# A two-batch attention and feed-forward layer: weighted values and denominators issued for four key blocks at a time

**Trace summary.** The page is one execution under the profiler, slowest core; times in us unless marked ns, Lnnn a source line. Parts: engine busy times, 40 slices in busy tenths (PEclk is TensorE's granted clock), DMA queues, the critical chain, the costliest instruction groups (busy, mean ns, idle before and its releaser), DMA issues.

```text
span 3455.7 us, 58204 instructions; the slowest of 8 cores (3432.0 to 3455.7 us)
## 1 busy us (share of the span) xinstructions
PE 2788.7 (81%) x20972; PEld 1069.3 (31%) x20972; DVE 788.8 (23%) x1025; ACT 2375.8 (69%) x3117; POOL 80.3 (2%) x95
## 2 busy tenths in 40 slices
PE   4787777789858888888888888888888888886878
PEld 2343333333332222222222222222222222222333
DVE  2323333323640110110101101101011011014664
ACT  2332222214449999999999999999999999994232
POOL 2000000000011000000000000000000000001110
PEclk9898888877969999999999999999999999998989
DMA  9534333353030010010000001001001003003111
GB/s 196 166 110 125 98 98 98 104 116 102 39 109 1 1 56 1 1 48 9 1 22 35 1 1 56 1 1 56 1 1 56 1 1 50 1 1 49 49 49 49
DMA packets 70419, 169.74 MB, mean 49 GB/s; under 512 B 6018, under 2 KB 43010, under 8 KB 65924
## 3 DMA queue, kind: packets, MB, share of 16 engines
q1 hardware_dynamic: 59492, 144.99, 13.3%
q0 software_dynamic: 10656, 21.04, 4.0%
HBM read 131.21 MB, written 55.84 MB: 54 GB/s over the span
## 4 chain that ended last, share of the span: by engine, by line
PE 53%; ACT 23%; issue 13%; DVE 7%; DMA 2%; ACTq 1%; DVEq 0%; SPq 0%
ACT PT L933 22%; PE PS L688 12%; PE PS L706 9%; PE PS L556 8%; PE PS L570 7%; PE PS L715 5%; PE PS L614 3%; DVE bst L316 2%; DVE MI L406 2%; PE PS L790 2%; PE PS L757 2%; PE PS L807 2%; PE PS L815 2%; PE PS L538 1%; DMA XS<-x_all 1%
## 5 line engine op out<-in xcount | busy, mean ns | idle before, releaser
L933 ACT ACTIVATE PT<-PS 128x820 bf16<-128x820 f32 x2560 | 1986.5, 852 | 145.2 <-PE PS L688 142.7
L688 PE MATMUL PS<-QT,KT 64*128 64x410 bf16 x5120 | 886.1, 340 | 346.4 <-ACT PT L933 269.5
L706 PE MATMUL PS<-PT,VP 128*64 128x410 bf16 x5120 | 690.2, 349 | 1.0 <-ACT PT L933 0.4
L688 PEld LDWEIGHTS PS<-QT,KT 64*128 64x128 bf16 x5120 | 282.7, 93 | 870.8 <-issue 870.5
L715 PE MATMUL PS<-PT,eg 128*1 128x410 bf16 x5120 | 441.1, 335 | 0.0
L427 DVE COPY MI<-PS 128x410 f32<-128x410 f32 x40 | 23.4, 585 | 1618.1 <-PE PS L715 1618.1
L556 PE MATMUL PS<-XT,KT 128*128 128x512 bf16 (+1 forms) x1344 | 292.0, 378 | 1.6 <-ACT QT L871 1.6
L706 PEld LDWEIGHTS PS<-PT,VP 128*64 128x64 bf16 x5120 | 181.0, 108 | 243.3 <-issue 243.3
L715 PEld LDWEIGHTS PS<-PT,eg 128*1 128x1 bf16 x5120 | 114.3, 79 | 420.4 <-issue 420.4
L570 PE MATMUL PS<-VP,XT 128*128 128x512 bf16 x1024 | 231.1, 388 | 0.0
L538 PE MATMUL PS<-id,XN 128*128 128x128 bf16 x512 | 58.8, 301 | 175.3 <-DVE XN L344 169.0
(11 more groups left out here) (96 smaller groups left out, 1250.6 us busy)
## 6 DMA issues: line engine op xcount, KB each, us to landing
XS<-x_all SPq DMA_DIRECT2D x16, 2048.0 KB, 14.0
kT_d<-VP SPq DMA_DIRECT2D x16, 1024.0 KB, 4.4
vP_d<-ST SPq DMA_DIRECT2D x16, 1024.0 KB, 6.7
KT<-kT_d SPq DMA_DIRECT2D x8, 2048.0 KB, 10.5
VP<-vP_d SPq DMA_DIRECT2D x8, 2048.0 KB, 15.9
XS<-x_all SPq DMA_DIRECT2D x16, 512.0 KB, 11.2
y<-XS SPq DMA_DIRECT2D x16, 512.0 KB, 2.6
xT_d<-XT SPq DMA_DIRECT2D x5, 1024.0 KB, 12.0
```

The lines of the kernel that those rows point to most:

```text
L688: i = e.matmul(bank(2 * (n % 2) + h)[:, 0:CW], KT[r:r + 64, k0:k0 + 128], QT[r:r + 64, q0:q0 + CW], start=True, stop=True, tile_position=( ...
L706: e.matmul(bank(4)[64 * h:64 * h + 64, 0:CW], VP[:, v0:v0 + 64], PT[:, p0:p0 + CW], start=(j == 0), stop=(j == NJ - 1), tile_position=(0, ...
L933: e.activation(out=PT[:, 2 * CW * slot:2 * CW * (slot + 1)].rearrange("p (h t) -> p h t", h=2), in_=bank(2 * (n % 2), 2).rearrange("p (h t ...
```

**Starting point.**

| what | before |
|---|---|
| runs | 3461.18, 3509.64, 3553.10 us, median 3509.64 |
| profiled execution | 3457.27 us, span 3455.7 us on the slowest core |
| cores of that execution | 3432.0 to 3455.7 us, mean granted clock 0.944 to 0.955 |
| TensorE matmul busy | 2788.7 us (81%) |
| ScalarE busy | 2375.8 us (69%) |
| VectorE busy | 788.8 us (23%) |
| exponentials, L933 | 2560, 1986.5 us busy, 145.2 us idle before them |
| scores, L688 | 5120 matmuls, 886.1 us |
| weighted values, L706 | 5120 matmuls, 690.2 us |
| denominators, L715 | 5120 matmuls, 441.1 us |

**Task.**

```python
def attn(x):                      # x is layer-normed
    v = x @ w_v + b_v
    wq, wk = split(x @ w_wqk + b_wqk)          # windows of 64
    wattn = softmax(wq @ wk.T * SCALE + w_bias)
    wout = wattn @ wv
    q, k = split(x @ w_qk + b_qk)              # all 8192 keys
    dots = q @ k.T + g_bias                    # g_bias depends on the key only
    attn = softmax(dots)
    out = attn @ v
    return (wout + out) @ w_out + b_out

def ffn(x):
    x_prev = shift(x, 1)
    xr = mu_r * x + (1 - mu_r) * x_prev
    xk = mu_k * x + (1 - mu_k) * x_prev
    return sigmoid(xr @ W_r.T) * (relu(xk @ W_k.T) ** 2 @ W_v.T)

x = x + attn(layernorm(x))
x = x + ffn(layernorm(x))
```

**Change tried.** TensorE issues weighted values and denominators once for four key blocks, after the second of two steps of scores, instead of once for two blocks. Scores are still issued for two blocks at a time, the denominators of a four-block group make two matmuls for each of the four rows, and the semaphore s_pv counts groups of four, so every wait on it is halved. The spreading of the denominators comes one step later.

```diff
--- before.py
+++ after.py
@@ -252,7 +252,7 @@
             e.wait_ge(s_wpv, NWU)
             for p in range(1, NP):
                 if p > 1:
-                    e.wait_ge(s_pv, 160 * (p - 1))
+                    e.wait_ge(s_pv, 80 * (p - 1))
                 e.dma_start(out=KT[:, 8192 * (p % 2):8192 * (p % 2 + 1)], in_=kT_d[p]
                             ).then_inc(s_lk[p % 2], 16)
                 e.dma_start(out=QT[:, NQ * (p % 2):NQ * (p % 2 + 1)], in_=qT_d[p]
...
@@ -421,7 +421,7 @@
 
             def attention_end(it):
                 p, c = it // NC, it % NC
-                e.wait_ge(s_pv, 32 * (it + 1))
+                e.wait_ge(s_pv, 16 * (it + 1))
                 if it >= 2:
                     e.wait_ge(s_mul, it - 1)
                 e.tensor_copy(out=accS[it % 2], in_=bank(4)[:, 0:CW]).then_inc(s_ca, 1)
@@ -691,14 +691,14 @@
                 i.then_inc(s_qk, 1)
 
             def weighted(st):
-                it, t = st // 32, st % 32
+                it, t = st // 16, st % 16
                 p, c = it // NC, it % NC
                 if t == 0 and c == 0:
                     e.wait_ge(s_lv[p % 2], 16 * (p // 2 + 1))
-                e.wait_ge(s_ex, 2 * st + 2)
+                e.wait_ge(s_ex, 4 * st + 4)
                 if t == 0 and it > 0:
                     e.wait_ge(s_ca, it)
-                for j in (2 * t, 2 * t + 1):
+                for j in range(4 * t, 4 * t + 4):
                     slot = (64 * it + j) % 8
                     for h in range(2):
                         v0 = 8192 * (p % 2) + 128 * j + 64 * h
@@ -708,12 +708,13 @@
                                  tile_position=(0, 64 * h), skip_group_check=True)
                 if t == 0 and it > 0:
                     e.wait_ge(s_cd, it)
-                for q in range(4):
-                    j, h = 2 * t + q // 2, q % 2
+                for z in range(8):
+                    q = z % 4
+                    j, h = 4 * t + z // 2, q % 2
                     slot = (64 * it + j) % 8
                     p0 = 2 * CW * slot + CW * h
                     i = e.matmul(bank(5)[32 * q:32 * q + 1, 0:CW], eg16[:, j:j + 1],
-                                 PT[:, p0:p0 + CW], start=(t == 0), stop=(t == 31),
+                                 PT[:, p0:p0 + CW], start=(j < 2), stop=(j >= 62),
                                  tile_position=(0, 32 * q), skip_group_check=True)
                 i.then_inc(s_pv, 1)
 
@@ -734,8 +735,9 @@
                 if 2 * st + 2 < NJ * NP * NC:
                     scores(2 * st + 2)
                     scores(2 * st + 3)
-                weighted(st)
-                if st % 32 == 4 and st >= 32:
+                if st % 2:
+                    weighted(st // 2)
+                if st % 32 == 5 and st >= 32:
                     denominators(st // 32 - 1)
             denominators(NP * NC - 1)
 
@@ -929,7 +931,7 @@
                 slot = n % 8
                 e.wait_ge(s_qk, n + 1)
                 if n >= 8:
-                    e.wait_ge(s_pv, n // 2 - 3)
+                    e.wait_ge(s_pv, n // 4 - 1)
                 e.activation(
                     out=PT[:, 2 * CW * slot:2 * CW * (slot + 1)].rearrange("p (h t) -> p h t", h=2),
                     in_=bank(2 * (n % 2), 2).rearrange("p (h t) -> p h t", h=2)[:, :, 0:CW],
```

More of the change, by code:

```diff
@@ L265, in sync_program @@
                                     ).then_inc(s_xr[b], 16)
-            e.wait_ge(s_pv, 1280)
+            e.wait_ge(s_pv, 640)
             e.dma_start(out=xh[0:2, :], in_=g["x_all"][2048:2050, :]).then_inc(s_xh, 16)
@@ L295, in gpsimd_program @@
                 e.tensor_tensor(out=x1[b], in0=x1[b], in1=cst_bc[:, :], op=AL.add).then_inc(s_pa, 1)
-            e.wait_ge(s_pv, 160 * 7)
+            e.wait_ge(s_pv, 80 * 7)
             weights(wf_k, g["f_wk"], s_fk)
             weights(wf_o, g["w_out"], s_fo)
-            e.wait_ge(s_pv, 160 * 8)
+            e.wait_ge(s_pv, 80 * 8)
             weights(wf_r, g["f_wr"], s_fr)
```

**Estimate beforehand.** The prediction took the attention stage as bound by a ScalarE-TensorE loop with little slack: 640 groups x 0.53 us = 339 us, taking 3461 to 3510 us to 3790 to 3850; it named 3825 us, range 3750 to 3930.

**Effect.** Change in run time: +9.9%.

| | before | after |
|---|---|---|
| runs, us | 3461.18, 3509.64, 3553.10, 3557.36 | 3805.58, 3838.36, 3959.31, 3992.57 |
| median, us | 3531.37 | 3898.84 |
| profiled execution: time, span, us | 3457.27, 3455.7 | 3805.58, 3804.0 |
| median span of the quieter die in it, us | 3439.5 | 3771.1 |
| ScalarE idle before the exponentials, us | 145.2 | 474.3 |

The kernel became slower: ratio 1.0986, 95% interval 1.0816 to 1.1157. The plain medians include executions in which one die ran at a lower granted clock and took longer, which the ratio leaves out, and what follows therefore compares the quieter die (the four cores with the shorter median span), core 7 of it, or executions whose cores all agree. The quieter die grew by 3771.1 - 3439.5 = 331.6 us.

What follows compares the result with a forecast made beforehand.

Steps and rivals of the forecast that it cites:

- bound by the waits between two engines: Attention stage: ScalarE's exponentials set the pace in a two-engine loop with little slack, ScalarE waiting 0.17 us per four exponentials.
- The size of the added stretch: TensorE between odd and next even score: four more weighted matmuls add about 0.35 us, four more denominators about 0.18.
- The two other sizes that the prediction named, 0.1 us and 0.74 us: Doubled group grows 0.1 us at most, end near 3520 us; or nothing saved, 0.74 us, about 3960. No separate chances.
- The slack elsewhere: Step without weighted work: gives nothing back, its scores waiting for banks ScalarE still reads; ScalarE already runs there without a gap.
- The slots of PT: Exponentials' wait for PT slots: not on the path, as the group ends about 2 us before the exponential needing them.
- The sum: Whole attention loop: 640 groups x 0.53 us = 339 us, leading from 3461 to 3510 us to 3790 to 3850.
- the boundaries between chunks of queries: Waits at the boundaries between chunks in attention: may give a little back, no size stated.
- Two terms of the path: Attention loop: 0.18 us from an exponential's end to the odd scores, and 1.56 us for ScalarE's two exponentials meanwhile.
- idle time of 0.68 us: ScalarE per four blocks: path 2.24 us against 1.56 us of exponentials, so 0.68 us idle instead of 0.15.
- The fear of a lower clock on an idler TensorE: TensorE's granted clock: could fall as it idles more, pushing the time up towards about 3960 us; no separate chance.

**Why the prediction was right.**

**The main cause.** In the attention loop the two score matmuls of a key block write to one of two pairs of PSUM banks, and ScalarE's exponential reads them. So the scores of an odd-numbered block (an odd score) can't start before the exponential of the block two before it has ended, and the next even score can't be issued until TensorE, which works in program order, has issued everything that stands between the two. The change put eight weighted and eight denominator matmuls there instead of four and four. From the odd score to the exponential of the next even one it is now 2.05 us instead of 1.53. The odd score starts 0.14 us after the exponential that it waits for, and ScalarE has two more exponentials to run, which end 1.50 us after that one. So ScalarE waits 0.14 + 2.05 - 1.50 = 0.69 us for every four blocks, where it waited 0.17. The traces show 0.69 to 0.70 and 0.15 to 0.17. On one core, the same in both traces, the attention loop lasts 2445.9 us instead of 2120.0, which is nearly all of the kernel's growth (331.6 us on the quieter die; ratio 1.0986, interval 1.0816 to 1.1157).

**It was shown by moving one thing.** With the same groups of four, but the next score issued between the weighted values and the denominators, the wait fell to 0.25 us and the kernel took 3486.48 us, 1.2% over the kernel before (interval 1.0 to 1.4%). With only the denominators back in groups of two, the wait was 0.52 us and the time 3659.33 us, in a single execution.

**Which engine limits.** The prediction took the loop as bound by the waits between two engines and not by TensorE's work. It held: TensorE's busy time fell from 2788.7 to 2596.8 us while the kernel became 10% slower. Four more matmuls per four blocks, issued ahead of the longer of TensorE's two waits, raised its busy time to 2742.0 us and left the attention loop at 2445.1 us on that core, against 2445.9. By the Trainium skill's first page, "Trainium Kernel Development and Optimization", section Performance Expectations, matmul busy time is a bad metric for how close a kernel is to roofline, because matmuls are pipelined; this case agrees so far as it goes, as the same matmuls show 192 us less of busy time in the slower kernel.

**The size of the added stretch.** The prediction read from the starts and lengths of the short groups that four more weighted matmuls would add about 0.35 us and four more denominators about 0.18, less than the 0.47 and 0.27 us of whole groups, as changes between kinds of matmul are saved. Measured, the groups of eight took 0.82 and 0.45 us: 0.35 and 0.18 more. What was saved is what a change of kind costs. Four weighted matmuls start within 0.19 us, and the next kind starts 0.28 us after the last of them (0.47 less 0.19), some 0.1 us more than the 0.17 to 0.19 us from one pair to the next. The Trainium skill, page "TensorEngine Tiling (Array Packing)", section Key Properties, says that a change of tiling mode drains TensorE; the trace fits this, since the three kinds here differ in how they divide the array (64 rows for scores, 64 columns for weighted values, 32 columns for denominators), and the 0.1 us stands at each change. That the drain alone makes up this 0.1 us isn't shown, as the kinds also differ in their operands and banks and no run changes one without the other. The saving is real: six changes per four blocks became three, and the two groups took 1.27 us by their starts instead of twice 0.74. But it came to about 0.2 us per four blocks, and 0.53 us of matmuls came in between two scores. The two other sizes that the prediction named, 0.1 us and 0.74 us, are both excluded by this.

**The slack elsewhere can't repay.** The prediction said that the step without weighted work gives nothing back, since its scores wait for banks that ScalarE still reads. The conclusion held and the reason was misplaced. The scores of that step don't wait: all four of its matmuls are issued right behind the group, at 2001.16 us in the trace. It is the scores of the next step that wait for ScalarE, for 0.98 and 0.40 us. Nothing is repaid because ScalarE then runs four exponentials in 3.10 us without a gap, so there is nothing to catch up with.

**The slots of PT.** PT holds the results of the exponentials in eight slots, and each is free again when the weighted work on it is done. The prediction held that waiting for slots isn't on the path. In the changed kernel's trace all of a group is issued about 2 us before the first exponential that needs one of its slots (2001.16 and about 2003.16), and none of ScalarE's idle time is put down to it. With only those waits made as coarse as the change makes them, the attention stage lasted 2119.4 us on that core beside 2120.0, and the one execution whose cores all agree took 3442.48 us beside 3444.66 to 3446.70 for the kernel before.

**The sum.** 640 groups times 0.53 us gave 339 us; the loop grew by 325.9. The term per group was right: four exponentials come every 3.79 us instead of 3.27, and 0.52 us for each group is 333 us. Of the small rest the boundaries between chunks of queries are the likely place: at one of them the weighted values started 0.51 us behind their odd score before the change and 0.28 us after it. That share was not isolated.

**What missed.** Two terms of the path were misread, and their errors nearly cancel. The prediction took 0.18 us from the end of an exponential to the odd score and 1.56 us for two exponentials; the traces have 0.14 and 1.50. Its idle time of 0.68 us came so near to the 0.69 measured partly by luck, though the part that the change adds, 0.53 us, doesn't hang on either term. The single number, 3825 us, was 74 us under the median of 3898.84 and 54 us over the 3771.1 us of the quieter die. The sum started from 3461 to 3510 us, while the quieter die of the kernel before took 3439.5; with that start the same term gives 3439.5 + 339 = 3778 us. The 3790 to 3850 us of the sum hold the executions of 3805.58 and 3838.36 us, and not those of 3959.31 and 3992.57 nor the median. The sum had no term for this spread, so where the median fell is no test of it. The fear of a lower clock on an idler TensorE did not come true: with TensorE busy 320.44 of 500 us instead of 418.49, the granted clock in the stage stayed at 1.00.

**What to carry to other kernels.**

When two engines hand tiles back and forth through two buffers, sum the times round the loop, from the end of the instruction that makes a buffer free to the start of the one that is fed through it, and compare the sum with what the other engine has to run meanwhile; everything issued in between counts, and busy shares don't show it. Grouping like work to save changes of kind can pay only if the larger group doesn't stand ahead of the instruction that feeds the busiest engine. If work is to be grouped, issue that feeding instruction in the middle of the group: here it brought 3486 us instead of about 3770 for the same groups. It won nothing over the small groups, which took about 3446.

**What was not expected of the hardware.**

Work of about 170 us on TensorE (2560 matmuls of 410 columns, four at a time in 0.27 us) vanished in waits, with ScalarE's wait unmoved at 0.69 to 0.70 us. And the granted clock stayed at its higher level, 1.00, in a stage where TensorE stood still for 0.98 us and then 0.40 us in every 3.79 us.
